# Last mixer: joined and padded narrow projections issued first, padded wide weights, more dummy matmuls on the way back

**Trace summary.** The page is one execution under the profiler, slowest core; times in us unless marked ns, Lnnn a source line. Parts: engine busy times, 40 slices in busy tenths (PEclk is TensorE's granted clock), DMA queues, the critical chain, the costliest instruction groups (busy, mean ns, idle before and its releaser), DMA issues.

```text
span 321.8 us, 7823 instructions; the slowest of 8 cores (316.5 to 321.8 us)
## 1 busy us (share of the span) xinstructions
PE 280.8 (87%) x3198; PEld 191.0 (59%) x3198; DVE 179.6 (56%) x527; ACT 151.3 (47%) x276; POOL 29.4 (9%) x57
## 2 busy tenths in 40 slices
PE   2789999989798978999989899888998899798983
PEld 1447774655465547997655466544557687585452
DVE  4365887255567454213564545835755786943564
ACT  6336664557242546554325463352466672321360
POOL 5001551000000006000000010000021000100110
PEclk9999999999999999999999999999995999967999
DMA  7999999500000000000000000000000000000000
GB/s 168 311 328 341 336 327 347 176 2 2 2 0 2 2 1 1 3 0 2 0 2 2 0 0 3 2 2 3 0 2 2 3 4 0 4 2 2 2 0 17
DMA packets 2307, 19.33 MB, mean 60 GB/s; under 512 B 224, under 2 KB 864, under 8 KB 1376
## 3 DMA queue, kind: packets, MB, share of 16 engines
q1 hardware_dynamic: 2272, 18.84, 18.2%
HBM read 18.71 MB, written 0.13 MB: 59 GB/s over the span
## 4 chain that ended last, share of the span: by engine, by line
PE 66%; DVE 21%; ACT 5%; issue 4%; DMA 2%; DVEq 1%; SPq 0%; ACTq 0%
PE PS L324 8%; PE PS L1799 6%; PE PS L1820 5%; PE PS L1328 3%; PE PS L1247 3%; PE PS L1211 2%; PE PS L1338 2%; PE PS L936 2%; PE PS L937 2%; PE PS L2192 2%; PE PS L1304 2%; DMA masks<-in_masks 2%; DVE turned L1442 2%; PE PS L2394 1%; PE PS L943 1%
## 5 line engine op out<-in xcount | busy, mean ns | idle before, releaser
L324 PE MATMUL PS<-masks 128*128 128x512 bf16 x186 | 49.5, 385 | 8.1 <-DVE ss L2527 1.1
L182 ACT ACT_TABLE_LOAD x32 | 41.1, 1283 | 1.3 <-PEq L2934 0.7
L324 PEld LDWEIGHTS PS<-masks 128*128 128x128 bf16 x186 | 15.9, 99 | 32.2 <-DVE mv L392 6.1
L1428 ACT ACTIVATE big<-PS 128x1536 f32<-128x1536 f32 (+2 forms) x15 | 17.6, 1194 | 21.3 <-PE PS L1328 21.3
L1247 PE MATMUL PS<-masks 128*128 128x256 bf16 (+1 forms) x104 | 19.6, 287 | 2.4 <-DVE qk L1446 1.5
L1846 ACT ACTIVATE big<-PS,w_l_attend 128x256 f32<-128x256 f32 x32 | 13.6, 478 | 10.5 <-PE PS L1820 10.5
L1442 DVE TENSOR_REDUCE turned<-PS 128x4 f32<-128x512 f32 (+1 forms) x16 | 14.6, 954 | 6.9 <-PE PS L1304 6.9
L1820 PE MATMUL PS<-UT,w_l_up 128*128 128x256 f32 x64 | 15.4, 384 | 0.9 <-ACT big L1846 0.9
L1247 PEld LDWEIGHTS PS<-masks 128*128 128x128 bf16 x104 | 9.2, 97 | 10.8 <-issue 3.8
L1799 PEld LDWEIGHTS PS<-w_l_down,big 128*128 128x128 f32 x128 | 15.3, 192 | 0.3
L1799 PE MATMUL PS<-w_l_down,big 128*128 128x128 f32 x128 | 15.4, 275 | 0.0
(11 more groups left out here) (415 smaller groups left out, 569.5 us busy)
## 6 DMA issues: line engine op xcount, KB each, us to landing
w_l_up<-in_l_up SPq DMA_DIRECT2D x2, 2048.0 KB, 33.4
w_l_down<-in_l_down SPq DMA_DIRECT2D x2, 2048.0 KB, 39.0
w_l_experts<-in_l_experts SPq DMA_DIRECT2D x1, 3038.0 KB, 14.8
w_l<-in_l SPq DMA_DIRECT2D x1, 2993.5 KB, 55.8
w_l_attend<-in_l_attend SPq DMA_DIRECT2D x1, 1724.0 KB, 21.6
w_l_mixer<-in_l_mixer SPq DMA_DIRECT2D x1, 913.0 KB, 46.7
w_l_mixer<-in_l_mixer SPq DMA_DIRECT2D x1, 689.0 KB, 16.7
masks<-in_masks SPq DMA_DIRECT2D x1, 272.0 KB, 5.2
```

The costliest lines, as they stand in the source:

```text
L182: act.preload_act_table(func)
L324: pe.matmul(self.PS[:, bank, :], self.ident_bf[:], self.masks[:, 0:512].bitcast(BF16), start=True, stop=True)
L1428: act.activation(ex[g % 2][:, :, c0:c1], PS[:, base:base + 4, c0:c1], ACT.Exp, scale=scale).then_inc(exp_ready, 1)
```

**Old kernel.**

| what | value |
|---|---|
| time, median of 3 | 324.32 us (323.9 to 325.13) |
| the profiled execution's own time | 323.57 us |
| its span, slowest core (core 4) | 321.8 us |
| spans of the 8 cores | 316.5 to 321.8 us |
| granted clock, mean of a core | 0.972 (core 4) to 0.994 |
| busy, core 4 | PE 87%, DVE 56%, ACT 47%, POOL 9% |

**Reference program.**

```python
def _L3_attn_ref(x, Wq, Wk, Wv, Wf1, Wf2, Wg1, Wg2, Wo, norm_w):
    ...
    H, M = (8, 64)
    DK = D // H
    def _gsa(q, k, v, s, g):
        def step1(hk, t):
            q_t, k_t, s_t, g_t = t
            hk = hk * jnp.exp(g_t)[:, :, None, :] + k_t[..., :, None] * s_t[..., None, :]
            ok = jnp.einsum('bhk,bhkm->bhm', q_t, hk)
            return (hk, ok)
        ...
        qv = jax.nn.softmax(ok, axis=-1)
        def step2(hv, t):
            qv_t, s_t, v_t, g_t = t
            hv = hv * jnp.exp(g_t)[..., :, None] + s_t[..., :, None] * v_t[..., None, :]
            ov = jnp.einsum('bhm,bhmv->bhv', qv_t, hv)
            return (hv, ov)
        ...
    q = jax.nn.silu(x @ Wq).reshape(b, n, H, DK)
    k = jax.nn.silu(x @ Wk).reshape(b, n, H, DK)
    v = (x @ Wv).reshape(b, n, H, DK)
    f = x @ Wf1 @ Wf2                       # Wf1 (128, 16), Wf2 (16, 512)
    log_f = jax.nn.log_sigmoid(f).reshape(b, n, H, M)
    s = 1.0 - jnp.exp(log_f)
    ov = _gsa(tm(q), tm(k), tm(v), tm(s), tm(log_f))
    out = tm(ov).reshape(b, n, d)
    gate = x @ Wg1 @ Wg2                    # Wg1 (128, 16), Wg2 (16, 128)
    out = out * jax.nn.sigmoid(gate)
    og = out.reshape(b, n, H, DK)
    og = og * jax.lax.rsqrt(jnp.mean(og * og, axis=-1, keepdims=True) + EPS)
    return (og.reshape(b, n, d) * norm_w) @ Wo

# the eight blocks, four mixers and four feed-forward parts, on x (8, 256, 128):
x = x + _layernorm(_L0_attn_ref(_layernorm(x, axis=-1), ...), axis=-1)
...
x = x + _layernorm(_L3_attn_ref(_layernorm(x, axis=-1), ...), axis=-1)
x = x + _layernorm(_L3_ffn_ref(_layernorm(x, axis=-1), ...), axis=-1)
return x
```

**Patch.** The two 16-column weights are joined to one of 128 columns (96 of them zero), and its product is the first that the stage issues. Its result is copied whole (128 rows) to `RT`, which both wide products then read; their weights are padded with zero rows to 128 rows. The three dummies between narrow and wide products go, as does the second copy. On the way back, a dummy behind `back_pairs` of each of the steps 2 to 7 (two at step 2) replaces the one at step 2.

```diff
--- before.py
+++ after.py
@@ -55,7 +55,7 @@
     "l1_up0": ("L1f_w1_0",), "l1_down0": ("L1f_w2_0",),
     "l1_up1": ("L1f_w1_1",), "l1_down1": ("L1f_w2_1",),
     "l2_mixer": ("cosH", "sinH", "L2a_wqkv", "L2a_wo", "L2a_partner", "L2a_gain", "L2a_mix", "L2f_gate", "L2f_gb", "L2f_w", "L2f_b"),
-    "l3": ("L3a_wq", "L3a_wk", "L3a_wv", "L3a_wf1", "L3a_wf2", "L3a_wg1", "L3a_wg2", "L3a_wo", "L3a_nw", "L3a_spread", "L3a_heads", "tree_masks",
+    "l3": ("L3a_wq", "L3a_wk", "L3a_wv", "L3a_narrow", "L3a_wf2", "L3a_wg2", "L3a_wo", "L3a_nw", "L3a_spread", "L3a_heads", "tree_masks",
            "L3f_gate", "L3f_eb", "L3f_up", "L3f_dnA", "L3f_dnB", "L3f_sup", "L3f_sdnA", "L3f_sdnB"),
 }
 
@@ -277,7 +277,6 @@
         self.negp = self.turned[:, 5:7, :].rearrange("p a (t c) -> p a t c", t=NT)
         self.qk = sb("qk", [P, 2 * HG, TOK])
         self.qT, self.kT = self.qk[:, 0:HG, :], self.qk[:, HG:2 * HG, :]
-        self.latT = sb("latT", [32, TOK])
         self.neg = [self.negp, sb("neg", [P, 2, NT, P])]
         self.cw_rows = self.neg[1][:, 0]
 
@@ -286,7 +285,6 @@
         self.acc = self.Y
 
 
-        self.g_f1, self.g_g1 = self.cwT32[0:16, :], self.latT[0:16, :]
         self.decay = self.chosen_up[:, 0, 0:SEQ]
         self.diagonals = [self.big[:, 4 + i, 0:P] for i in range(2)]
         self.room = self.packed["l0_experts"][:, self.at["L0f_w1"]:self.at["L0f_b2"]]
@@ -2041,6 +2039,7 @@
     *weighted, soft_slots, scaled0, scaled1, q_flat, k_flat, qk_flat, v_flat = cut(
         net.room, [HALF, HALF, FULL, HALF, HALF, HALF, HALF, HALF, LEVELS * P])
     nil, start = kept[1][:, 0:TOK].bitcast(BF16), soft_slots
+    narrow_rows = net.RT[:]
     scaled_soft = [scaled0, scaled1]
     q_rows, k_rows, qk_rows = (a.rearrange("p (g t) -> p g t", g=2) for a in (q_flat, k_flat, qk_flat))
     v_by_level = v_flat.rearrange("p (l c) -> p l c", l=LEVELS)
@@ -2069,25 +2068,24 @@
         return ap.rearrange("p (s c) -> p s c", s=HP)[:, :, t * P:(t + 1) * P]
 
     norm(net, net.X, "ln", T=net.UT, before=before, table=ACT.Silu)
-    with net.stage("l3proj", "projected taken narrow copied wide decay_ready s_ready suffixed u_copied k_copied gate_lin gate_ready multiplied cleared") as (
-            block, projected, taken, narrow, copied, wide, decay_ready, s_ready, suffixed, u_copied, k_copied, gate_lin, gate_ready, multiplied, cleared):
+    with net.stage("l3proj", "narrow narrowed projected taken k_copied wide gate_lin decay_ready s_ready suffixed u_copied gate_ready "
+                   "multiplied cleared") as (
+            block, narrow, narrowed, projected, taken, k_copied, wide, gate_lin, decay_ready, s_ready, suffixed, u_copied, gate_ready,
+            multiplied, cleared):
         @block.tensor
         def _(pe):
             net.after(pe, "pe")
+            pe.matmul(PS[:, 6, 0:TOK], w["L3a_narrow"][:], net.UT[:], start=True, stop=True).then_inc(narrow, 1)
             for n, (name, g) in enumerate((("L3a_wk", 0), ("L3a_wk", 1), ("L3a_wq", 0), ("L3a_wq", 1))):
                 pe.matmul(PS[:, n, 0:TOK], w[name][:, g, :], net.UT[:], start=True, stop=True).then_inc(projected, 1)
-            pe.matmul(PS[0:16, 6, 0:TOK], w["L3a_wf1"][:], net.UT[:], start=True, stop=True).then_inc(narrow, 1)
-            pe.matmul(PS[0:16, 7, 0:TOK], w["L3a_wg1"][:], net.UT[:], start=True, stop=True).then_inc(narrow, 1)
-            net.keep_warm(pe, WARM_WIDE, bank=5)
-            pe.wait_ge(copied, 1)
+            pe.wait_ge(narrowed, 1)
             for i in range(2):
                 for s in (2 * i, 2 * i + 1):
-                    ins = pe.matmul(PS[:, 4 + i, s % 2 * TOK:(s % 2 + 1) * TOK], w["L3a_wf2"][:, s * P:(s + 1) * P], net.g_f1,
+                    ins = pe.matmul(PS[:, 4 + i, s % 2 * TOK:(s % 2 + 1) * TOK], w["L3a_wf2"][:, s * P:(s + 1) * P], narrow_rows,
                                     start=True, stop=True)
                 ins.then_inc(wide, 1)
-            pe.wait_ge(copied, 2)
-            for t in range(NT):
-                ins = pe.matmul(PS[:, 6, t * P:(t + 1) * P], net.g_g1[:, t * P:(t + 1) * P], w["L3a_wg2"][:], start=True, stop=True)
+            for t in range(NT):
+                ins = pe.matmul(PS[:, 6, t * P:(t + 1) * P], narrow_rows[:, t * P:(t + 1) * P], w["L3a_wg2"][:], start=True, stop=True)
             ins.then_inc(gate_lin, 1)
 
         @block.scalar
@@ -2117,13 +2115,9 @@
         def _(dve):
             net.after(dve, "dve")
             dve.wait_ge(narrow, 1)
-            dve.tensor_copy(net.g_f1, PS[0:16, 6, 0:TOK]).then_inc(copied, 1)
+            dve.tensor_copy(narrow_rows, PS[:, 6, 0:TOK]).then_inc(narrowed, 1)
             dve.wait_ge(taken, 1)
-            for l in range(4):
-                dve.tensor_copy(packed(k_even[:, l * TOK:(l + 1) * TOK], l), even(k_flat, l)).then_inc(k_copied, 1)
-            dve.wait_ge(narrow, 2)
-            dve.tensor_copy(net.g_g1, PS[0:16, 7, 0:TOK]).then_inc(copied, 1)
-            for l in range(4, LAST):
+            for l in range(LAST):
                 dve.tensor_copy(packed(k_even[:, l * TOK:(l + 1) * TOK], l), even(k_flat, l)).then_inc(k_copied, 1)
             dve.wait_ge(taken, 2)
             dve.tensor_tensor(qk_rows, q_rows, k_rows, ALU.mult).then_inc(multiplied, 1)
@@ -2426,10 +2420,10 @@
 
             for n in range(LEVELS):
                 back_pairs(n)
+                if n >= 2:
+                    net.keep_warm(pe, WARM_LEVEL + (n == 2), bank=5)
                 if 3 <= n < 3 + HP:
                     diag(n - 3)
-                elif n == 2:
-                    net.keep_warm(pe, WARM_LEVEL, bank=5)
                 if n:
                     values(n - 1)
             values(LEVELS - 1)
@@ -2878,8 +2872,9 @@
         "L2a_mix": np.repeat(np.stack([a["L2_attn_pair_mix"][h // 2, o, h % 2] for h in HEAD_OF for o in (h % 2, 1 - h % 2)]).reshape(HEADS, 2), HD, 0),
         "L2f_gate": a["L2_ffn_gate_w"].T, "L2f_gb": row("L2_ffn_gate_b"),
         "L2f_w": a["L2_ffn_expert_w"].transpose(2, 0, 1).reshape(P, E * P), "L2f_b": a["L2_ffn_expert_b"],
-        "L3a_wq": spaced(a["L3_attn_Wq"]), "L3a_wk": spaced(a["L3_attn_Wk"]), "L3a_wv": a["L3_attn_Wv"], "L3a_wf1": a["L3_attn_Wf1"],
-        "L3a_wf2": a["L3_attn_Wf2"], "L3a_wg1": a["L3_attn_Wg1"], "L3a_wg2": a["L3_attn_Wg2"], "L3a_wo": a["L3_attn_Wo"],
+        "L3a_wq": spaced(a["L3_attn_Wq"]), "L3a_wk": spaced(a["L3_attn_Wk"]), "L3a_wv": a["L3_attn_Wv"],
+        "L3a_narrow": np.pad(np.concatenate([a["L3_attn_Wf1"], a["L3_attn_Wg1"]], axis=1), ((0, 0), (0, P - 32))),
+        "L3a_wf2": np.pad(a["L3_attn_Wf2"], ((0, P - 16), (0, 0))), "L3a_wg2": np.pad(a["L3_attn_Wg2"], ((16, P - 32), (0, 0))), "L3a_wo": a["L3_attn_Wo"],
         "L3a_nw": col("L3_attn_norm_w"), "L3f_gate": a["L3_ffn_gate_w"].T, "L3f_eb": row("L3_ffn_expert_bias"),
         "L3f_up": a["L3_ffn_w_up"].transpose(2, 0, 1),
         "L3f_sup": a["L3_ffn_shared_w_up"].T,

```

**Predicted.** The slowest core sets the time, with TensorE leading and half clock deciding which core is last: 324.3 - 3.2 (way-back fall) - 0.9 (way in) + 0.5 (dummies) = 320.7, with a little taken back 321.2 us, range 318.9 to 324.8.

**Effect.** The edit saved 1.2% of the run time.

| | before | changed |
|---|---|---|
| time, median | 324.32 us (323.9 to 325.13, 3 executions) | 319.69 us (318.59 to 319.83, 4 executions) |
| ratio, 95% interval | 1 | 0.9878 [0.9844, 0.9912] |
| spans of the eight cores in the profile | 316.5 to 321.8 us | 314.9 to 316.8 us |

By the ratio the kernel became 1.2% faster, about 4 us; the two medians lie 4.6 us apart. In some executions one die of the chip is disturbed as a whole; the medians and comparisons leave these out.

What follows compares the result with a forecast made beforehand.

Steps and rivals of the forecast that it cites:

- The fall on the way back: Last mixer's way back: half clock at about 283 to 293 us costs 3.2 us; dummies prevent it on every core.
- The dummies' own cost: Way back, one dummy becomes seven: 0.21 us each at full clock, two or three charged, 0.5 us.
- The way in at full clock: From the projections to the level tree: joined and first, the narrow product brings 0.9 us at the tree.
- the early issue: Way in: narrow result copied while the four other projections run, so wide matmuls start about 1.2 us earlier.
- that wait: Way in: ScalarE gets q about 0.4 us later, so the second half of the pairs still waits for its gate.
- The step that failed: Way in: full-row wide matmuls may also shorten the clock fall, up to 2 us more on some cores; outside the sum.
- an allowance: Whole kernel: a little taken back in case one core still falls (323.9 us), moving 320.7 to 321.2 us.
- The forecast's other side: Falls stay on one core, five dummies cost 2.1 us, later way-in fall takes the 0.9 gain: 326.2 us; slower 0.13.

**Why the prediction was right in its direction, and what it mis-sized.**

**The main cause.** The slowest core lost time at half TensorE clock (1.2 instead of 2.4 GHz) in two places of the last mixer, and the change took nearly all of both away. Before, seven of eight cores were at half clock for part of 240 to 252 us, and two cores in 281 to 293 us; the one core with both took 321.8 us and was the slowest. After, one core fell briefly at the first place (316.8 us), none at the second. With the way back changed alone the kernel took 321.13 us (ratio 0.992) and no core fell there, but six at the way in; with the way in changed alone it took 322.1 us (0.9923) and three fell on the way back; with both 319.69 us (0.9878). The two gains overlap, since one core sets the time: each change alone leaves the other fall to set it. On top of this the way in became 0.8 to 1.1 us shorter at full clock.

**The fall on the way back, priced at 3.2 us and held to be stopped by the dummies: right.** Measured in the stage itself, from the first masking to the product with the diagonal, the two cores that fell before took 15.05 and 15.14 us, the others 12.18 to 12.21: 2.9 us by that point. With the way in changed alone the kernel took 318.64 and 319.14 us in the executions without a fall there and 321.77 to 322.9 us in those with one: 2.6 to 4.3 us. In the profiles of all eight kernels with seven dummies none of 64 cores fell; with one dummy, 5 of 16. That 3.2 fits so well is partly luck. It was the difference of a core with both falls and one with the fall at the way in alone (321.8 less 318.6 us), and these two were not alike at the way in: about 6.8 and 10.1 us at half clock. Core 0, with 6.8 us there as well, took 317.2 us, and against it the price is 4.6 us.

**The dummies' own cost, 0.5 us: right, a little high.** Over the same stretch nine of the eleven cores at full clock took 12.18 to 12.21 us with one dummy (two took 12.55), and of the 64 with seven dummies all took 12.54 to 12.69. So six dummies cost 0.37 us, since some fell into waits.

**The way in at full clock, 0.9 us: the size held, the cause only in part.** From the first projection to the first transposes of the level tree the unchanged way in took 11.18 to 11.46 us, the changed one 10.36 to 10.41: 0.8 to 1.1 us. The prediction gave it to the early issue. Issued first but with the two narrow products left apart, it took 10.76 to 10.87 us; joined and padded but issued last, 10.58 to 10.89 us; only both together gave 10.4. So order and joining each bring a part, and neither the whole. Padding made the wide products start 0.22 us earlier (2.26 against 2.48 us) and left the transposes where they were on six of eight cores (10.32 to 10.42 us without it). The wide products did start 1.39 us earlier (predicted 1.2), but the chain then runs over ScalarE: silu of q, a 1.28 us table load, three sigmoids, the gate, and TensorE waits 0.67 us for it. The prediction named that wait, and took 0.3 us off for it.

**The step that failed: what the change does to the clock at the way in.** The prediction left it out of its sum, as a thing that full-row products "may also shorten, for up to 2 us more on some cores". It was worth 1.3 to 1.5 us of the slowest core: on one chip the kernel took 321.13 us with the falls there kept and 319.65 and 319.81 us in two variants without them. The prediction's sum of the fall on the way back, the way in and the dummies was 320.7 us, 1.0 above the measured 319.69; the other 0.5 us up to its 321.2 was an allowance. Its reason was wrong as well. Full rows are not needed: joined but unpadded, with wide products of 32 rows, no core fell (319.65 us). Nor is early issue: with the narrow product last and padded none fell (319.81 us), nor with it last and unpadded (320.16 us). What makes the falls frequent are wide and gate products, with the copies that feed them, of 16 rows. With the narrow products split and first, 16 rows, four of eight cores fell (ratio 0.9943); with nothing but zeros added, to 32 rows everywhere, none (0.9883); with zeros only in the narrow products' columns, five (0.9891). Over all profiles: 22 of 32 cores with 16 rows, 1 of 48 with 32 or 128, and that one began near 244 us, behind 4 us in which TensorE was busy for only 2.47. The other timed executions of the kernels with seven dummies point the same way: by span and mean clock, 22 of 144 cores spent over 11 us at half clock with 16 rows and 1 of 160 with more. That one, in the joined, unpadded kernel (318.2 us, 12.7 us at half clock), shows that 32 rows make the long fall rare, not impossible; where in the kernel it lay no trace shows.

**What the account left out: a third fall.** Some cores are at half clock for about 3.4 us at 84 to 92 us, or near 181 us, far ahead of the mixer. The change doesn't touch this, and the prediction has no term for it. In the profiles of the four kernels in which no core fell in the last mixer the slowest core, 317.6 to 318.0 us, had it every time; the cores without any of the three falls took 314.6 to 317.2 us. It also accounts for why four to five cores down at the way in gave 322.15 us once and 320.25 us the other time: in the first, three cores had that fall as well (320.6, 319.6 and 320.6 us), in the second the cores with the long fall did not (318.1 and 318.0 us). So part of how close the forecast came is chance: its sum follows the losses of one core, and after the change another core with another loss sets the time.

**The forecast's other side.** Falls that stay on one core, with five dummies at half clock: 324.3 and 2.1 us add up to 326.4 us, not to the 326.2 given. It did not come about; no core fell on the way back.

**A busy engine lost its clock.** In the two split kernels that differ in the rows of the copies, wide and gate products alone, on one core of each, TensorE was busy 5.00 of 5.00 us ahead of the fall, and the core with 16 rows fell to half clock while the one with 32 did not. The Trainium skill, in "TensorE: Matmul & The Clock Gate" (Part 1: The HAM clock gate), ties the half rate to an idle engine and the full rate to a busy one. By that rule, read with the profile's busy time, the two should have kept the clock alike; the measurement decides, and a busy engine with 16-row products lost its clock here. That the rows cost no time the trace confirms: eight passes took 1.99 us with 16 rows, with 32, and with 128 where the padded product is issued last; in the changed kernel, 1.89 us, as k and q took there too. The same page, in "Why this matters for your kernels", says that a product contracting over 32 rows takes as long as one over 128, and the trace agrees.

**What stays open.** Row counts between 16 and 32, and the wide products apart from the gate's and from the copies, weren't tried; the variants with 16 and 32 rows were profiled once each. Why 16 rows matter is not shown. Nor is it shown why, of cores with the same program, only some fall in one execution, or what brings the third fall.

**What to carry to other kernels.**

A product over few rows costs TensorE the same time as a full one, but here it also cost the clock of the stage behind it. Join or zero-pad operands of 16 rows to 32 where a stage of many small products follows; it was free here. Put dummies where TensorE waits anyway in a stage of small products: six more cost 0.37 us and saved some 3 us on the cores that would have fallen. With a time that is the slowest of many cores, list what each core lost and where; the sum must hold for the core with all falls, and a fall that is repaired alone leaves the next one to set the time, here in the end one far ahead of the stage that was changed.

**What was not expected of the hardware.**

Zeros changed the granted clock. On one chip, padding the copies, wide and gate products from 16 to 32 rows, with the same instructions, order and durations, took the cores at half clock from 5 of 8 to 0 of 8; on another chip the 16-row kernel with 16-column narrow products had 4 of 8. Padding on to 128 rows brought nothing that could be told apart (ratios 0.9878 and 0.9887).
